# Taking the mean off the sampled keys ahead of the score products

**Profile.** One profiled execution on the slowest core, in us unless ns is written; L12 is line 12 of the kernel. 1 busy time (PEld: TensorE's weight loads), 2 busy tenths in 40 slices (PEclk: granted clock), 3 DMA queues, 4 the chain that ended last, 5 costly groups with the idle time before them and its releaser, 6 DMA issues.

```text
span 2878.7 us, 45564 instructions
## 1 busy us (share of the span) xinstructions
PE 2752.3 (96%) x15040; PEld 2279.3 (79%) x15040; DVE 1885.6 (66%) x3678; ACT 1137.6 (40%) x1983; POOL 1129.8 (39%) x1376
## 2 busy tenths in 40 slices
PE   7999999999999999999999999999999999999999
PEld 6878788787887878788787887878878787887877
DVE  3575765757667585765757657586665857657575
ACT  3343342434424343343433424344343433434343
POOL 2144351543615344251443605435152443514425
PEclk9999999999999999999999999999999999999999
DMA  5203012020211202112030111202112020120201
GB/s 160 75 2 98 24 59 61 19 91 13 70 50 38 83 2 94 28 48 72 2 105 17 63 57 39 76 9 79 42 37 83 2 97 24 56 65 11 83 13 59
DMA packets 145866, 151.64 MB, mean 53 GB/s; under 512 B 23039, under 2 KB 93695, under 8 KB 145639
## 3 DMA queue, kind: packets, MB, share of 16 engines
q1 hardware_dynamic: 141063, 145.64, 15.9%
q0 software_dynamic: 4576, 2.96, 0.6%
HBM read 79.97 MB, written 68.58 MB: 52 GB/s over the span
## 4 chain that ended last, share of the span: by engine, by line
PE 79%; DVE 13%; issue 4%; DMA 2%; POOL 1%; ACT 1%; SPq 0%; DVEq 0%; POOLq 0%; ACTq 0%
PE dense L825 47%; PE turn L835 6%; PE score L933 6%; PE score L1047 5%; DVE prob L1338 4%; PE score L825 3%; DVE k_pairs L1311 3%; PE dense L1023 3%; PE turn L1011 3%; PE score L1001 2%; DVE negmax L1327 2%; PE dense L1035 2%; DMA qg<-q_rows,qidx 1%; DVE delta L1351 1%; POOL qg L562 1%
## 5 line engine op out<-in xcount | busy, mean ns | idle before, releaser
L571 POOL TENSOR_SCALAR onehot<-cst,idxc 97x1024 fp32r<-97x1024 f16 x128 | 375.1, 2938 | 243.9 <-PE dense L1035 243.9
L825 PE MATMUL dense<-xT,w_q 128*128 128x512 f32 x1536 | 380.2, 398 | 6.5 <-DVE v_x L1420 5.8
L825 PE MATMUL dense<-w_g,x2T 128*128 128x512 f32 x1536 | 381.1, 397 | 0.0
L562 POOL DMA_INDIRECT qg<-q_rows,qidx x128 | 125.2, 978 | 605.2 <-DVE qidx L1318 570.3
L825 PE MATMUL dense<-w_v,xT 128*128 128x512 f32 x1536 | 357.3, 392 | 0.0
L825 PEld LDWEIGHTS dense<-w_v,xT 128*128 128x128 f32 x1536 | 286.0, 188 | 58.9
L825 PEld LDWEIGHTS dense<-xT,w_q 128*128 128x128 f32 x1536 | 280.2, 188 | 65.1 <-issue 10.2
L825 PEld LDWEIGHTS dense<-w_g,x2T 128*128 128x128 f32 x1536 | 280.2, 188 | 53.7
L1274 DVE TENSOR_REDUCE mval<-score 128x8 f32<-128x360 f32 x256 | 136.1, 532 | 262.4 <-PE score L933 262.4
L825 PE MATMUL dense<-xT,w_k 128*128 128x512 f32 x1152 | 301.1, 414 | 1.1
L514 POOL TENSOR_SCALAR vep<-mv 128x1 f32<-128x1 f32 (+1 forms) x262 | 50.4, 192 | 608.5 <-DVE mv L1139 592.8
(11 more groups left out here) (127 smaller groups left out, 4907.7 us busy)
## 6 DMA issues: line engine op xcount, KB each, us to landing
stage<-in_x SPq DMA_DIRECT2D x128, 256.0 KB, 3.5
q_rows<-q_phase SPq DMA_DIRECT2D x128, 256.0 KB, 2.3
v_x<-in_x SPq DMA_DIRECT2D x128, 256.0 KB, 4.4
out<-v_x SPq DMA_DIRECT2D x128, 256.0 KB, 2.0
qg<-q_rows,qidx POOLq DMA_INDIRECT x128, 2.4
k_samples<-scratch SPq DMA_DIRECT2D x6, 240.0 KB, 4.3
ks<-k_samples SPq DMA_DIRECT2D x16, 90.0 KB, 2.5
before_loop<-in_trig SPq DMA_DIRECT2D x2, 516.0 KB, 5.1
```

What stands on the lines that cost most here:

```text
L562: pool.indirect_dma_start(qg[0:HU, p, :], None, q_rows[:, :], bass.IndirectOffsetOnAxis(ap=qidx[0:HU, p:p + 1], axis=0)).then_inc(q_gather ...
L571: pool.tensor_scalar(oh[0:KR, p % 4, :], cst16[0:KR, 0:L], idxc[0:KR, p:p + 1], None, ALU.is_equal).then_inc(oh_ready, 1)
L825: m = mm(dst, l, r, start=(n == 0), stop=(n == len(todo) - 1))
```

**Old kernel.**

- time, median of 3 runs: 2882.65 us (2880.17 to 2882.83)
- span of the profiled execution: 2878.7 us
- TensorE busy: 2752.3 us, 96%
- VectorE busy: 1885.6 us, 66%
- ScalarE busy: 1137.6 us, 40%
- GpSimd busy: 1129.8 us, 39%
- chain that ended last, by engine: TensorE 79%, VectorE 13%, issue 4%, DMA 2%
- score products with `kbd` (L933) on that chain: 6%

**Task.**

```python
x = layernorm(x)
Q, K, V = heads(x @ Wq.T + bq), heads(x @ Wk.T + bk), heads(x @ Wv.T + bv)
K_samp = K[:, :, idx_k, :]                                   # 45 sampled keys of each head
scores = einsum('bhld,bhud->bhlu', Q, K_samp) * scale
M = scores.max(-1) - scores.mean(-1)                         # one number for each query row
_, top_idx = top_k(M, 45)
ctx = broadcast(V.mean(axis=2))                              # every row gets the mean of V ...
ctx.at[top_idx].set(softmax(Q_top @ K.T * scale) @ V)        # ... but the 45 chosen ones
x = x + ctx @ Wo.T + bo
x = x + real(ifft(fft(layernorm(x)) @ w)) + bias
```

**Change tried.**

`kbd` loses its four mean columns and is 180 columns wide. The small scaling writes the means back into `ksum`, and a new subtraction takes them off all 720 key columns of `kbd` in place, before `kbd_ready` is set. The product then gives scores with the mean already taken off, and the maximum of a score tile goes to `mval` with no subtraction behind it; the semaphore between the two goes too.

```diff
-    SW = 4 * U + 4
+    SW = 4 * U
...
-                dve.wait_ge(kbd_step, i * 5 + 4)
+                dve.wait_ge(kbd_step, i * 6 + 4)
                 v.tensor_reduce(ksum[:, :, :], kbd[:, :, 0:4 * U].rearrange("p g (h u) -> p g h u", h=4), AX_X,
                                 ALU.add).then_inc(kbd_step, 1)
-                dve.wait_ge(kbd_step, i * 5 + 5)
-                v.tensor_scalar(kbd[:, :, 4 * U:SW], ksum[:, :, :], 1.0 / U, None, ALU.mult).then_inc(kbd_ready, 1)
+                dve.wait_ge(kbd_step, i * 6 + 5)
+                v.tensor_scalar(ksum[:, :, :], ksum[:, :, :], 1.0 / U, None, ALU.mult).then_inc(kbd_step, 1)
+                dve.wait_ge(kbd_step, i * 6 + 6)
+                by_head = kbd[:, :, :].rearrange("p g (h u) -> p g h u", h=4)
+                v.tensor_tensor(by_head, by_head, ksum[:, :, :].unsqueeze(3).broadcast_to([P, CT, 4, U]),
+                                ALU.subtract).then_inc(kbd_ready, 1)
...
-                        v.tensor_reduce(mslot, s[:, :, 0:4 * U].rearrange("p t (h u) -> p t h u", h=4), AX_X,
-                                        ALU.max).then_inc(m_max, 1)
-                        dve.wait_ge(m_max, i * 16 + use + 1)
-                        v.tensor_tensor(mslot, mslot, s[:, :, 4 * U:SW], ALU.subtract).then_inc(m_free, 1)
+                        v.tensor_reduce(mslot, s.rearrange("p t (h u) -> p t h u", h=4), AX_X,
+                                        ALU.max).then_inc(m_free, 1)
```

More of the change, by code:

```diff
@@ L239, in build @@
         m_full = sem("m_full")
-        m_max = sem("m_max")
         m_free = sem("m_free")
```

**Predicted.** TensorE was taken to set the pace while queries are projected, waiting for VectorE only at each batch's head. Subtraction and handover add 14.3 us, narrower products save 3.5: 2882.65 + 14.3 - 3.5 = 2893.5 us, range 2888.5 to 2898.

**Effect.** Change in run time: +0.43%.

The changed kernel took 2894.49 us, median of 5 runs (2893.03 to 2896.07), against 2882.65 us before (5 runs, 2880.17 to 2884.25): 11.84 us more, a ratio of 1.0043, 95% interval 1.0031 to 1.0056. It is slower by about 0.4%. The ratios here are the recorded ones; they are not the quotient of the two medians (1.0041 here) and differ from it by up to 0.0007 in what follows.

A forecast was written before the change was run, and what follows sets the result against it.

The forecast's parts named there:

- the one join where TensorE waits for VectorE: Head of each batch, first score product: no slack, fifteen of sixteen batches wait, about 0.4 us each, 6.3 us in all.
- Its price: The 128x720 subtraction on VectorE's chain at the batch head: 0.91 us, plus 0.04 us for the handover, 0.95 us.
- How often: Batch heads without slack: 15 of 16 pay the added delay; about 0.9 us of slack hides it in the first.
- the term, 14.3 us: Added VectorE chain time at the batch heads: 0.95 us times 15 batches, 14.3 us more.
- What the narrower product gives back: Score products on TensorE, four columns less each: 3.4 ns an instruction, 3.5 us saved over 1,024.
- What the 256 small subtractions were worth: Behind the score maxima: removing 41.5 us of VectorE saves nothing, since VectorE waits for TensorE there.
- The way to the other side: VectorE's 2.60 us gap at the loop's turn: cut by 1.0 us or more, delay vanishes, time about 2879 us.
- the sum: Whole kernel: 2882.65 + 14.3 - 3.5 = 2893.5 us.

**Why the prediction was right.**

The prediction was 2893.5 us, slower, within 2888.5 to 2898; the kernel took 2894.49 us against 2882.65 before, ratio 1.0043 (1.0031 to 1.0056).

- **Main cause.** The change costs time because the new subtraction, 0.91 us long, stands in a chain on VectorE for which TensorE waits at the head of 14 of the 16 batches. The prediction said that the one join where TensorE waits for VectorE while the scores are made is the head of a batch, where the first score product needs the sampled keys, and that a subtraction over 128x720 put there delays TensorE by its whole length. That is what happened: the first score product starts 1.17 us after the start of the small scaling that makes the means, in place of 0.23 us, and with the subtraction left out it is 0.23 us again. Summed over the 14 batches that wait, the first products start 12.3 us later behind that scaling. With only that subtraction left out the kernel took 2880.0 us, a ratio to before of 1.0001 (0.9991 to 1.0010), and with the mean taken off the 180 sampled columns, ahead of their spreading to 720, it took 2880.58 us (0.9999, 0.9990 to 1.0009) with the same result as the change.
- **Its price.** Put at 0.91 us, beside rows of 2,293 ns for an operation over 2,048 columns and 0.90 us for a reduction over 720; measured 907 ns. How the first row leads there is not said: in proportion it would give 0.81 us. The Trainium skill, "VectorE: DVE Perf Modes", section on the TRN2 errata, gives (N+151)/0.96 ns for an fp32 `tensor_tensor` add over N columns. An estimate by it for 720 columns is 907 ns; the trace of this subtraction agrees.
- **How often.** Counted as 15 batches without slack; it was 14, and five of them had some. The 15 waits listed for the kernel before were 5 of products and 10 of weight loads (the load of a product's operand into TensorE, which starts ahead of it), and the five fall in batches that are among the ten. The first batch hid the delay, as said, and the last did too: VectorE's pause of 2.60 us between two passes of the batch loop does not stand ahead of it there, and from the end of the spreading to the first product it takes 3.09 us in both kernels. Of the other fourteen, nine pay 0.94 us; in five the first product of the kernel before already started 0.05 to 0.24 us later than the keys alone required, and they pay 0.70 to 0.89 us. So the term, 14.3 us, was 2.0 us too large.
- **What the narrower product gives back.** Put at 3.5 us; the score steps (a batch's eight rounds of score products with the query projections between them) fell by 3.1 us over the kernel in one trace of the changed kernel and by 2.9 us in a second one, and with the four columns put back they were 3.4 us longer.
- **What the 256 small subtractions were worth.** Said to be nothing, though they are 41.5 us of VectorE. Left out of the kernel before alone, 2879.33 us against 2880.61 (ratio 0.9993, 0.9983 to 1.0002): no gain clear of the noise.
- **The way to the other side**, a shorter pause between two passes of the loop from a shorter body, did not occur: 2.60 us before and after.

What the sum lacked is the attention stage (from the first transposition of attention weights to the first product of the output projection), which the change does not touch: 532.3 us in the trace of before, 539.6 and 537.3 us in two of the changed kernel. A batch of it is 1.4 us longer than the usual 33.2 us where VectorE's second normalization of attention weights starts together with GpSimd's one-hot and takes 2.40 us in place of 0.75 to 1.6. That fell on 2 batches before and on 6 and 5 after; but on 6 as well where the subtraction was left out and the time was that of before. With a few traces of each it stays open whether the change makes this more frequent on average. The corrected terms, 12.3 - 3.1 = 9.2 us, are within the interval of the ratio (8.9 to 16.1 us). The remaining 2.6 us of the 11.84 are about two such long batches; that they are these is not shown. So the mechanism was right, but that the forecast came within 1 us of the measured time is in part luck: its main term was 2.0 us too large, and about as much came from elsewhere.

**What to carry to other kernels.**

Before moving work from many places into one, look at which engine waits at each: 256 operations in a stage where VectorE waited for TensorE cost nothing that could be measured, and 16 operations at a join where TensorE waited for VectorE cost 12.3 of the 14.5 us that they took. Work that must stand on such a join goes where the tile is narrowest, here ahead of the spreading of the sampled keys to four heads (0.35 us at 180 columns against 0.91 at 720). When waits are counted from a profile, count batches, not rows: a product and its weight load can be listed for the same wait.

**What the runs showed of the hardware.**

- With the subtraction done twice in the chain, TensorE idled 2.08 us at a batch's head, and its granted clock was 0.76 over the next 7 us. The clock fell so in seven batches, whose score steps took 34.3 us in place of 32.65. A second subtraction so cost 28 us by the ratios where the first had cost 12: a wait has a second price once the clock falls behind it. The idle stretches were 1.86 to 2.15 us in these seven batches and 1.68 to 2.17 us in seven others where the clock stayed at 1.00, so their length alone does not decide. With one subtraction, in the first trace of the changed kernel, they were 0.62 to 1.39 us, and the clock over the 7 us behind them was 1.00 in every batch.
- An operation of VectorE that takes 0.75 us where it runs undisturbed, the normalization of 90x1024 attention weights, took 2.40 us when GpSimd's one-hot started 0.01 us behind it, and 0.95 us when that started 0.27 us behind. In the eight traces the one-hot started 0.00 to 0.05 us behind it in all 40 batches with the long time; in six batches it started 0.07 to 0.11 us behind, and the operation took 0.75 to 0.78 us. The Trainium skill, "SBUF — State Buffer", section "Who interferes with whom", says that a `tensor_scalar` on SBUF in a two-port mode and a GpSimd operation exclude each other, and the later one waits for the earlier to end. The trace agrees that they hinder each other; that the operation runs in such a mode cannot be read from it. Who waits for whom it does not settle: at the places with 2.40 and 0.95 us GpSimd was still in a short operation of 0.40 us (from 880.01 and from 705.42 us) when VectorE's began, and spans on GpSimd are rough.
